# A transformer layer on one core: feed-forward weights prepared at other places and in other pieces

**Trace summary.** One profiled execution on the slowest core, in us unless ns is written; L12 is line 12 of the kernel. 1 busy time (PEld: TensorE's weight loads), 2 busy tenths in 40 slices (PEclk: granted clock), 3 DMA queues, 4 the chain that ended last, 5 costly groups with the idle time before them and its releaser, 6 DMA issues.

```text
span 988.5 us, 16486 instructions
## 1 busy us (share of the span) xinstructions
PE 928.7 (94%) x5790; PEld 286.9 (29%) x5806; DVE 834.2 (84%) x1516; ACT 759.2 (77%) x1408; POOL 157.5 (16%) x298
## 2 busy tenths in 40 slices
PE   4799999999999999999999999999889988899997
PEld 3343222222222222222222222222122224444443
DVE  6597999999999999999999999999883237878873
ACT  4322689888888888988999899988886657866664
POOL 3500012111121111212211123111112210112100
PEclk9899999999999999999999999999999999999998
DMA  8310111131021123312232112513340004411000
GB/s 298 94 37 1 33 38 39 34 78 41 23 55 50 48 55 95 96 34 60 76 121 54 38 39 82 121 54 103 114 137 12 12 10 131 137 43 43 33 22 33
DMA packets 38041, 64.90 MB, mean 66 GB/s; under 512 B 3654, under 2 KB 19014, under 8 KB 37702
## 3 DMA queue, kind: packets, MB, share of 16 engines
q1 hardware_dynamic: 37958, 63.85, 22.3%
HBM read 42.27 MB, written 21.23 MB: 64 GB/s over the span
## 4 chain that ended last, share of the span: by engine, by line
PE 71%; ACT 15%; DVE 6%; issue 5%; DMA 2%; SPq 1%; POOL 0%; ACTq 0%; POOLq 0%; DVEq 0%
PE ps L446 21%; PE ps L429 12%; PE ps L385 12%; PE ps L363 8%; ACT PB L773 6%; PE ps L590 6%; PE ps L326 4%; DVE mx L1014 3%; PE ps L638 3%; PE ps L614 3%; ACT PB L857 1%; ACT XV L835 1%; PE ps L412 1%; DVE XV L1108 1%; DMA tu<-wkT 1%
## 5 line engine op out<-in xcount | busy, mean ns | idle before, releaser
L1014 DVE TENSOR_REDUCE mx<-ps 128x1 f32<-128x512 f32 x1024 | 635.4, 683 | 49.8 <-PE ps L385 43.5
L773 ACT ACTIVATE PB<-ps 128x512 f32<-128x512 f32 x1024 | 537.2, 600 | 93.8 <-PE ps L429 93.1
L429 PE MATMUL ps<-QK 50*128 50x512 f16 x1024 | 301.0, 384 | 15.2 <-ACT PB L773 13.9
L385 PE MATMUL ps<-QK 48*128 48x512 f16 x1024 | 303.1, 385 | 10.2 <-issue 5.6
L446 PE MATMUL ps<-PB,Vg 128*32 128x512 f32 x2048 | 274.6, 608 | 1.6 <-ACT PB L773 0.8
L385 PEld LDWEIGHTS ps<-QK 48*128 48x128 f16 x1024 | 75.5, 93 | 206.5 <-DVE mx L1014 175.5
L429 PEld LDWEIGHTS ps<-QK 50*128 50x128 f16 x1024 | 73.0, 93 | 197.1 <-ACT PB L773 148.7
L363 PE MATMUL ps<-XV,wqk 128*128 128x512 f16 x384 | 111.4, 386 | 1.1 <-DVE wmean L951 1.1
L1247 POOL TENSOR_SCALAR nmb<-nm 128x16 f16<-128x16 f32 x32 | 6.6, 206 | 539.1 <-DVE nm L1019 539.1
L590 PE MATMUL ps<-wo,XV 128*128 128x512 f32 x128 | 61.0, 609 | 0.0
L446 PEld LDWEIGHTS ps<-PB,Vg 128*32 128x32 f32 x2048 | 40.4, 108 | 69.9 <-issue 47.7
(11 more groups left out here) (126 smaller groups left out, 654.1 us busy)
## 6 DMA issues: line engine op xcount, KB each, us to landing
parts_d<-spl SPq DMA_DIRECT2D x64, 128.0 KB
att_d<-OS SPq DMA_DIRECT2D x32, 256.0 KB
QK<-parts_d SPq DMA_DIRECT2D x48, 128.0 KB, 4.5
QK<-parts_d SPq DMA_DIRECT2D x16, 256.0 KB, 4.2
XV<-att_d SPq DMA_DIRECT2D x2, 2048.0 KB, 8.6
QK<-rden_d SPq DMA_DIRECT2D x8, 512.0 KB, 7.5
wqk<-x SPq DMA_DIRECT2D x16, 256.0 KB, 3.9
out<-PB SPq DMA_DIRECT2D x16, 256.0 KB, 2.0
```

What stands on the lines that cost most here:

```text
L385: nc.tensor.matmul(ps[:, at % S_BANKS, :], QK[rows, sup % 2, 2 * set_ + p, 0, half * HALF + qt * P:half * HALF + (qt + 1) * P], QK[rows, s ...
L429: nc.tensor.matmul(ps[:, tile_bank_of(place), :], QK[rows, sup % 2, 2 * set_ + p, 1, kt * P:(kt + 1) * P], QK[rows, sup % 2, 2 * set_ + p, ...
L773: nc.scalar.activation(PB[:, at % 3, i, :], ps[:, tile_bank_of(tile_place(sup * 4 + step // KEYT, step % KEYT, i)), :], ACT.Exp, scale=exp ...
L1014: nc.vector.tensor_reduce(mx[:, v % 2, idx, kh:kh + 1], ps[:, at % S_BANKS, :], AX.X, ALU.max).then_inc(s_used, 1)
```

**Timings so far.**

| what | value |
|---|---|
| median of 3 runs | 991.39 us (988.03 to 992.25) |
| the profiled execution's own time, its span | 990.27 us, 988.5 us |
| PE busy | 928.7 us (94%) |
| DVE busy | 834.2 us (84%) |
| ACT busy | 759.2 us (77%) |
| POOL busy | 157.5 us (16%) |
| chain that ended last, by engine | PE 71%, ACT 15%, DVE 6%, issue 5% |
| ACT sums (line 755), one quarter | 1352 ns (gate, up), 1378 ns (down) |
| ACT signs (line 762), one quarter | 1442 ns (gate, up), 1478 ns (down) |

**Reference program.**

```python
# x: 2 x 1024 x 512, 32 heads of 16, inner width 1376
x = x + attention(layernorm(x))          # softmax(q k^T / 4) v, then w_o
def bitlinear(x, w, scale):
    w_mean = mean(abs(w))                            # one number per matrix
    w_q = clip(round(w / (w_mean + 1e-5)), -1, 1)    # ternary weights
    return einsum('...i,oi->...o', x, w_q * w_mean * scale)
xq = int4_quant(layernorm(x))
gate = square(relu(bitlinear(xq, w_gate, s_gate)))
up = bitlinear(xq, w_up, s_up)
x = x + bitlinear(int8_quant(up * gate), w_down, s_down)
```

**Patch.** Gate's weights are loaded, summed, rounded and signed in the opening, into other buffers (half of QK, wo and part of PB), on ACT between the value copies; the second pair of constant rows of QK is written after that, and the first transposed scores wait for gate's factor too. Up and down take sums and signs in 16 pieces each, one behind the first exponential of steps 2 to 7 of a unit, so that each pass spreads over three units. Rounding stays in quarters.

```diff
-WEIGHT_LOADS = (13, 18, 23)
-WEIGHT_SUMS = (14, 19, 24)
-WEIGHT_MEANS = (16, 21, 26)
-WEIGHT_ROUNDS = (17, 22, 27)
+PIECES = 16
+WEIGHT_LOADS = (None, 13, 20)
+WEIGHT_SUMS = (None, 14, 21)
+WEIGHT_MEANS = (None, 17, 24)
+WEIGHT_ROUNDS = (None, 17, 24)
+WEIGHT_SIGNS = (None, 18, 25)
...
         def raw(w, q):
             n = QUARTERS[w]
+            if w == 0 and q < 2:
+                return QK[:, 1].rearrange("p q h t -> p (q h t)").bitcast(F32)[:, q * n:(q + 1) * n]
+            if w == 0:
+                return (wo[:, :, :], PB[:, 0])[q - 2].rearrange("p k n -> p (k n)")[:, 0:n]
...
+        def piece(view, w, m):
+            n = QUARTERS[w] // 4
+            return view(w, m // 4)[:, m % 4 * n:(m % 4 + 1) * n]
...
         # PE: first transposed scores of unit 0
                     pe.wait_ge(aux_in, 128)
                     pe.wait_ge(v_copy, TILES)
+                    pe.wait_ge(w_fac, 1)
...
         # PE: value tiles of the opening, behind tile t
+                if t == 9:
+                    pe_mean(pe, 0)
...
+        def act_abs_gate(act, q):
+            if q % 2 == 0:
+                act.wait_ge(raw_in[0][q // 2], 32)
+                act.wait_ge(w_low, 3)
+            nc.scalar.activation(ternq(0, q), raw(0, q), ACT.Abs, accum_out=wsum[:, 0, q:q + 1]).then_inc(w_abs, 1)
+        def act_ternary(act, w, m):
+            act.wait_ge(w_round[w], m // 4 + 1)
+            nc.scalar.activation(piece(ternq, w, m), piece(raw, w, m), ACT.Sign, bias=magic_neg[:]).then_inc(w_tern[w], 1)
+        def act_pieces(act, at, r):
+            if r < 2:
+                return
+            for w in (1, 2):
+                m = 6 * (at - WEIGHT_SUMS[w]) + r - 2
+                if 0 <= m < PIECES:
+                    act_abs(act, w, m)
+                m = 6 * (at - WEIGHT_SIGNS[w]) + r - 2
+                if 0 <= m < PIECES:
+                    act_ternary(act, w, m)
...
                 act_exp(act, sup, step, 0)
+                act_pieces(act, at, r)
                 act_exp(act, sup, step, 1)
...
-                if r in (4, 6):
-                    for w in range(3):
-                        if at - WEIGHT_SUMS[w] in (0, 1):
-                            act_abs(act, w, 2 * (at - WEIGHT_SUMS[w]) + r // 6)
-                        if at - WEIGHT_ROUNDS[w] in (0, 1):
-                            act_ternary(act, w, 2 * (at - WEIGHT_ROUNDS[w]) + r // 6)
...
         # ACT: opening
                 act_value_copy(act, t)
+                if t in (3, 4, 5, 6):
+                    act_abs_gate(act, t - 3)
+                if t in (11, 12, 13, 14):
+                    act_ternary_gate(act, t - 11)
...
+            act.wait_ge(w_tern[0], 4)
...
         # DVE: opening, maxima k = 0 to 63
                 if k == 33:
                     dve_weights(dve, 0, 256, 256, 5)
+                    dve_total(dve, 0)
+                if k == 41:
+                    dve_factor(dve, 0)
...
         # POOL: opening, behind the first split of maxima
+            for q in range(4):
+                pool_round(pool, 0, q)
...
         # SP: opening
             sp_parts_out(sp, 5)
+            sp_weight_half(sp, 0, 0)
+            sp_weight_half(sp, 0, 1)
+            sp_max_rows(sp, 0)
+            sp.wait_ge(w_tern[0], 4)
             sp_aux_rows(sp, 1)
-            sp_max_rows(sp, 0)
```

More of the change, by code:

```diff
@@ L126, in build @@
         expscale = sb("expscale", [P, 3], F32)
-        wsum = sb("wsum", [P, 3, 4], F32)
+        wsum = sb("wsum", [P, 3, PIECES], F32)
         wtot = sb("wtot", [P, 3], F32)
@@ L329, in pe_tile_values, with mean_bank @@
                 last.then_inc(v_psum, 1)
+        def mean_bank(w):
+            return MEAN_BANK if w else 3
         def pe_mean(pe, w):
             pe.wait_ge(w_tot, w + 1)
-            pe.wait_ge(job_copy, WEIGHT_MEANS[w] + JOBS_AHEAD)
-            nc.tensor.matmul(ps[:, MEAN_BANK, 8 * w:8 * w + 1], ones[:], wtot[:, w:w + 1], start=True, stop=True)\
+            if w > 0:
+                pe.wait_ge(job_copy, min(JOBS, WEIGHT_MEANS[w] + JOBS_AHEAD))
+            nc.tensor.matmul(ps[:, mean_bank(w), 8 * w:8 * w + 1], ones[:], wtot[:, w:w + 1], start=True, stop=True)\
                 .then_inc(w_psum, 1)
@@ L691, in _ @@
             for w in range(3):
-                pe.wait_ge(w_tern[w], 4)
+                pe.wait_ge(w_tern[w], PIECES if w else 4)
             pe.wait_ge(w_fac, 3)
@@ L746, in act_weights, with act_abs, act_ternary_gate @@
                 .then_inc(w_high, 1)
[L748 to L753, removed]
-                act.wait_ge(down_zero, 1)
[L755 to L762, removed]
+        def act_abs(act, w, m):
+            half = m // (PIECES // 2)
+            if m % (PIECES // 2) == 0:
+                act.wait_ge(raw_in[w][half], 48 if (w, half) == (2, 1) else 32)
+                if m == 0:
+                    act.wait_ge(w_low, 5)
+            if w == 2 and m == 12:
+                act.wait_ge(down_zero, 1)
+            nc.scalar.activation(piece(ternq, w, m), piece(raw, w, m), ACT.Abs, accum_out=wsum[:, w, m:m + 1]).then_inc(w_abs, 1)
+        def act_abs_gate(act, q):
[3 more added lines that the diff above has]
+            nc.scalar.activation(ternq(0, q), raw(0, q), ACT.Abs, accum_out=wsum[:, 0, q:q + 1]).then_inc(w_abs, 1)
+        def act_ternary_gate(act, q):
+            act.wait_ge(magic_set, 2)
+            act.wait_ge(w_round[0], q + 1)
+            nc.scalar.activation(ternq(0, q), raw(0, q), ACT.Sign, bias=magic_neg[:]).then_inc(w_tern[0], 1)
+        def act_ternary(act, w, m):
[11 more added lines that the diff above has]
+                    act_ternary(act, w, m)
         exp_reg = nc.scalar.alloc_register("exp_reg")
@@ L895, in _ @@
             for w in range(3):
-                act.wait_ge(w_tern[w], 4)
+                act.wait_ge(w_tern[w], PIECES if w else 4)
             act_xq_copy(act, 0)
@@ L944, in dve_total @@
         def dve_total(dve, w):
-            dve.wait_ge(w_abs, 4 * w + 4)
-            nc.vector.reduce_sum(wtot[:, w:w + 1], wsum[:, w, :], AX.X).then_inc(w_tot, 1)
+            dve.wait_ge(w_abs, 4 + PIECES * w)
+            nc.vector.reduce_sum(wtot[:, w:w + 1], wsum[:, w, 0:PIECES if w else 4], AX.X).then_inc(w_tot, 1)
         def dve_factor(dve, w):
             dve.wait_ge(w_psum, w + 1)
-            nc.vector.tensor_scalar(wmean[:, w:w + 1], ps[:, MEAN_BANK, 8 * w:8 * w + 1], 1.0 / (INTER * HID), None, ALU.mult)\
+            nc.vector.tensor_scalar(wmean[:, w:w + 1], ps[:, mean_bank(w), 8 * w:8 * w + 1], 1.0 / (INTER * HID), None, ALU.mult)\
                 .then_inc(w_step, 1)
@@ L1049, in dve_tail @@
                     for w in range(3):
-                        dve.wait_ge(w_tern[w], 4)
+                        dve.wait_ge(w_tern[w], PIECES if w else 4)
                     dve_centre(dve, 0)
@@ L1268, in pool_round @@
                 own_wait(pool, w_fac, w + 1)
-            own_wait(pool, w_abs, 4 * w + 4)
+            own_wait(pool, w_abs, 4 + PIECES * w)
             nc.gpsimd.tensor_scalar(raw(w, q), raw(w, q), wrec[:, w:w + 1], MAGIC, ALU.mult, ALU.add).then_inc(w_round[w], 1)
@@ L1292, in pool_superunit @@
                             pool_round(pool, w, q)
-                if at == WEIGHT_ROUNDS[1] + 2:
-                    own_wait(pool, w_tern[1], 4)
-                    own_wait(pool, vg_ready, 2 * (at // 4) + 2)
+                if at == WEIGHT_SIGNS[1] + 3:
+                    own_wait(pool, w_tern[1], PIECES)
+                    own_wait(pool, job_split, job_in(at - 1) + 1)
                     nc.gpsimd.memset(XV[ILAST:P, 3, 2 * DQ - HID:2 * DQ], 0.0).then_inc(down_zero, 1)
@@ L1305, in pool_att @@
                 for w in range(3):
-                    pool.wait_ge(w_tern[w], 4)
+                    pool.wait_ge(w_tern[w], PIECES if w else 4)
             if t == BT:
@@ L1502, in sp_weight_half @@
             if w == 0:
+                if h == 1:
+                    sp.wait_ge(w_low, 3)
+                    sp.wait_ge(xn_ready, 4)
+                for q in (2 * h, 2 * h + 1):
+                    sp.dma_start(raw(0, q), wgT[q * P:(q + 1) * P, :]).then_inc(raw_in[0][h], 16)
+                return
+            if w == 1:
                 if h == 0:
@@ L1506, in sp_weight_half @@
                     sp.wait_ge(vg_ready, 2 * SPB)
-            else:
-                sp.wait_ge(w_tern[w - 1], 2 * h + 2)
-            if w < 2:
                 for q in (2 * h, 2 * h + 1):
-                    sp.dma_start(raw(w, q), (wgT, wuT)[w][q * P:(q + 1) * P, :]).then_inc(raw_in[w][h], 16)
+                    sp.dma_start(raw(1, q), wuT[q * P:(q + 1) * P, :]).then_inc(raw_in[1][h], 16)
                 return
+            sp.wait_ge(w_tern[1], PIECES // 2 * (h + 1))
             w = wdT[0:(IT - 1) * P, :].rearrange("(k p) n -> p k n", p=P)
```

**After the run.** Change in run time: -1.5%.

The changed kernel takes 976.42 us (976.0 to 976.81) where the kernel before takes 991.74 us on the same chip: a ratio of 0.985, 95% interval 0.9827 to 0.9873, or 15 us less. The forecast was 985 us, range 976 to 993: the right side, but the gain is more than twice the 6.4 us forecast. The profiled spans are 988.5 us before and 974.2 after.

What follows compares the result with a forecast made beforehand. Mid-kernel, PE, DVE and ACT were taken to run nearly full, with weights costing about 21.5 us, falling to 11.2. Saving 10.3 and adding 4 in the opening: 991.4 - 10.3 + 4 = 985 us, range 976 to 993.

Steps and rivals of the forecast that it cites:

- whole quarters stall PE: Attention units with two whole quarters on ACT: PE's three tile banks cannot bridge a 1.33 us piece; 18.8 us over twelve units.
- the forecast's 1.57 and 0.91 us each: Extra time over a clean unit: 1.57 us with two whole quarters on ACT, 0.91 with a mean.
- gate's departure saves 7.2 us in the units and costs about 4 in the opening: Gate leaving the units saves 6.3 and 0.9 us; later first transposed scores and a busier opening add 4 us.
- the price of a unit with pieces: Units with up and down pieces: 1.1 us for six sum, 0.8 for six sign pieces; eight full 7.6, four partial 1.8.
- 0.5 and 0.45 forecast: ACT time of one 344-column piece, scaled from the 1.33 us quarter: 0.5 us for a sum, 0.45 for a sign.
- ACT's slack: ACT's spare time in a unit without weight work: some 2.36 us, 0.3 us per step.
- at best: Six pieces per unit, 3.0 or 2.7 us, exceed ACT's 2.36 us of slack by at least 0.65 or 0.35 us.
- a mismatch of phase: Some added loss in units with six pieces, raising 0.65 and 0.35 us to 1.1 and 0.8.
- pieces and the other engines would be out of step: The phase mismatch in units with pieces, bringing the cost to 1.1 us for sums and 0.8 for signs.

**Why the gain was twice the forecast.**

**Main cause.** Most of the 15 us come from cutting ACT's weight work into pieces so short that PE is hardly held up. With the very same 64 pieces of up and down in the same units, only grouped, the kernel takes 976.42 us (single, a burst of 0.47 us), 987.53 (in pairs, 0.95 us) and 989.8 (in threes, 1.41 us), against 990.74 for the kernel before in the rounds of the grouped ones. The place counts as well, and so does gate's departure: with gate alone moved to the opening and up and down left in whole quarters, the kernel took 987.18 us, with single pieces at the quarters' old place, behind the fourth exponential of a step, 979.57 (on another chip, where the kernel before takes 992.21), and behind the first 976.42. That makes about 3.6 us for gate (2.0 by its trace), 7.6 for the cutting and 3.2 for the place. These parts are no fixed shares: behind the first exponential, single pieces are worth 13.4 us against threes.

Units of the traces, beside a clean one (without weight work) of 20.45 us, in which PE stands idle ahead of its transposed scores for 0.0 us and DVE waits for PE's score tiles for 0.2:

| ACT work in the unit | longest burst | unit, us | over clean | PE idle, us | DVE waits, us |
|---|---|---|---|---|---|
| before: two quarters, behind the fourth exponential | 1.33 us | 22.02 | 1.57 | 0.9 | 0.6 |
| six pieces in threes, behind the first | 1.41 us | 22.07 | 1.62 | 0.8 | 1.3 |
| six pieces in pairs, behind the first | 0.95 us | 21.66 | 1.21 | 0.3 | 1.0 |
| six single pieces, behind the fourth | 0.47 us | 21.31 | 0.86 | 0.0 | 0.6 |
| six single pieces, behind the first (the change) | 0.47 us | 20.75 | 0.30 | 0.0 | 0.2 |

With bursts of 1.3 us and more the loss stands in part in PE's own idle time; with pairs, and with single pieces behind the fourth exponential, most of what shows is DVE waiting for tiles of PE.

**That whole quarters stall PE, and what they cost: right.** In units 14 to 25 of the kernel before, ten with quarters and two with the mean of a matrix lost 17.7 us over twelve clean ones, 17.5 at the forecast's 1.57 and 0.91 us each. PE, which runs in order, waits in this kernel for an exponential three tiles back before it fills a bank again; in unit 14 it stood 0.9 us for that before the change, and 0.0 after it.

**That gate's departure saves 7.2 us in the units and costs about 4 in the opening: right in its parts.** With gate alone moved, the five units that had held its work fell to 20.44 us each, 7.2 us in all. In the changed kernel the first exponential comes 3.05 us late, as the first transposed scores do, and unit 0 is 1.23 us longer: 4.3 against the 4 forecast. That the sum came out is partly luck: 1.74 us of it are the constant rows of QK, which the first scores waited for (writing them two sign quarters earlier gave these back, and the kernel took 974.3 us), about 1.3 the busier opening ahead of them, and 1.2 a stretch of unit 0 at half of TensorE's clock that was not foreseen.

**The step that failed: the price of a unit with pieces, put at 1.1 us (six sum pieces), 0.8 (six sign pieces) and 0.45 (four pieces).** Measured: 0.30 to 0.32 us for six pieces of either kind and 0.08 for four. For eight full and four partial units that is 2.8 us, not 9.4, and these 6.6 us are most of the 8 to 9 that the forecast was short. The piece was sized fairly (0.5 and 0.45 forecast, 0.47 measured for both). The room for it was not. The forecast took ACT's slack as 20.45 - 18.09 = 2.36 us per unit, from the busy time, and charged what went beyond it, 0.65 and 0.35 us "at best". But the records of exponentials overlap: each counts about 0.60 us, and in a row the next one starts after 0.48 (four in 1.91 us, from 407.77 to 409.68 us in the kernel after). A busy time with short gaps in it thus overstates what the engine needs. ACT's timeline of a clean unit of the kernel before, from the first exponential of step 2 to the first of the next unit:

```profile
379.62 2.01 ACT L773 ACTIVATE PB<-ps 128x512 f32<-128x512 f32 x4
...
393.89 0.60 ACT L732 ACTIVATE qk<-ps 128x512 f32<-128x512 f32 x1
394.53 1.57 ACT L773 ACTIVATE PB<-ps 128x512 f32<-128x512 f32 x3
```

That is 14.9 us; the 24 exponentials and the one copy of queries or keys in it need 25 x 0.48 = 12.0 back to back, which leaves 2.9, and six pieces need 6 x 0.47 = 2.8. They just fit, and "at best" was no floor: by this count 4.0 us of the forecast's 9.4 fall away. The other 5.4 us were a mismatch of phase, 0.45 us in each of the twelve units; what is left to put down to it is 2.8.

The Trainium skill, in "ScalarE: Activation LUTs", section "What ACT_TABLE_LOAD costs", says that back-to-back activations overlap by about 93 ns. The trace agrees: the exponential at 404.37 us has a record of 0.57 us, and the piece behind it starts after 0.48.

**That pieces and the other engines would be out of step was not wrong as an idea, but it hangs on the place.** The same single pieces behind the fourth exponential cost 0.86 us per full unit, within the 0.8 to 1.1 that the forecast gave to pieces behind the first; there they cost 0.30. What in PE's order makes the difference was not isolated: in the 21.31 us unit PE shows 21.29 busy.

**The rest.** Units 26 to 29 gave 4.1 us, some of it clock: before, units 28 and 29 each held a stretch at the lower of TensorE's two clock levels (1.2 against 2.4 GHz), after, only unit 28. Unit 29, without its stretch, fell from 21.46 to 20.23 us. A unit 28 with such a stretch lasted 22.94 us (the change) and one without it 21.41 (single pieces behind the fourth exponential, with no weight work in unit 28 of either), so one costs about 1.5 us. At the very end the last eleven down products took 4.88 us before, 3.92 after, as the clock rose during them. Nothing in the change aims at either; as far as the forecast goes, these some 2 us are luck.

**What to carry to other kernels.**

Extra work on a nearly full engine that others wait for is worth cutting until a piece is about as short as one of the engine's regular instructions (here 0.47 us beside exponentials every 0.48), and then the place within the step is worth trying as well: here the same instructions cost 1.62, 1.21, 0.86 or 0.30 us per unit by grouping and place alone. The room is to be counted from the pitch of instructions in a row (the time from one start to the next), not from the busy time. Whole quarters against pieces is not a matter of total work: the pieces are more work in all, and ACT's busy time rose by 7 us while the kernel became 15 us faster.

**What the runs showed of the hardware.**

The fall of TensorE's clock in unit 0 does not follow the idle time right ahead of it. With PE idle for 2.19 us before its first transposed scores, the stretch from 113.10 to 116.50 us was granted 0.50 of full speed, the lower of the two levels; with that idle time cut to 0.66 us, it was still 0.51 from 111.70 to 115.10. Before the change it was 1.00 there. What ahead of unit 0 brings it stays open. The windows of the kernel before, unit 28 with it, and of the kernel after, unit 0:

```profile
113.10:116.50 3.40, 3.40 (x25) 0.87 (x23) 3.29 (x6) 2.98 (x7) 0.00 (x0) 1.00 0.13 16
699.50:702.90 3.40, 3.40 (x16) 0.58 (x15) 1.89 (x3) 1.73 (x4) 0.66 (x4) 0.51 0.00 0
```

```profile
113.10:116.50 3.40, 3.40 (x17) 0.54 (x15) 2.02 (x4) 1.34 (x3) 0.00 (x0) 0.50 0.00 0
116.50:119.90 3.40, 3.40 (x27) 0.98 (x23) 3.13 (x6) 3.20 (x7) 0.00 (x0) 1.00 0.00 1
```

In a half-clock stretch of 3.40 us all of PE's time counts as busy, with 17 matmuls instead of 25 to 27: a full PE column alone does not show such a loss, the granted clock does. The accumulator read behind a sum was cheap in this stream: its record shows 0.19 us, but the next exponential starts 0.09 us after it (405.23 and 405.32 us in the kernel after).
